# Attention scores on the two halves of the matmul array: two matmuls of 64 rows in place of two of 128 rows with zero-padded queries

## The chip, the cores and the metric

The kernel runs on the eight cores of one Trainium2 chip. Every core has the same program and works on one element of the batch, without any exchange between cores. The metric is the device time in microseconds (us) of the slowest core. TensorE (PE in the rows) does the matmuls and, in an instruction of its own, loads the weights of each (PEld); VectorE is DVE, ScalarE is ACT, GpSimd is POOL, SyncE is SP.

## The reference

The layer normalises its input and adds to it an attention block and a feed-forward block, both fed by the normalised rows. On each core T = 2048 tokens of width C = 1024, H = 16 heads of Dh = 64:

```python
xn = _layernorm(x, axis=-1)
q = (xn @ wq_w.T + wq_b).reshape(B, T, H, Dh)      # k and v likewise
scores = jnp.einsum('bthd,bshd->bhts', q, k) * scale
scores = jnp.where(key_mask, scores, -jnp.inf)
attn = jax.nn.softmax(scores, axis=-1)
out = jnp.einsum('bhts,bshd->bthd', attn, v).reshape(B, T, C)
attn_out = out @ wo_w.T + wo_b
# feed-forward: bit_linear(xn, w1) -> depthwise conv of 3 taps -> silu -> bit_linear(h, w2)
x = x + attn_out + ffn_out
```

The contraction of the scores is over the 64 elements of a head, half of the array's 128 rows.

## The kernel before

**Layout.** Keys and queries are kept transposed, with two heads (a *head pair*, `hp`) on the 128 partitions: head 0 of the pair on partitions 0 to 63, head 1 on 64 to 127. `kT` (named `kroll` in the rows) holds two head pairs of 2048 keys. `qz` holds four query blocks; each is 1024 columns wide: 512 queries of head 0 with zeros on the partitions of head 1, then the same 512 queries of head 1 with zeros on the partitions of head 0. The zeros come from `hmask`, a 128x2 tile of ones and zeros that GpSimd fills at the start (L332).

**The attention loop.** There are `NIT` = 32 iterations (8 head pairs, 4 blocks of 512 queries), and each has `NT` = 16 steps, one for each block of 128 keys: `NSTEP` = 512 steps in all. In a step TensorE runs, in this order (`a_tensor`):

1. `scores(i + 1)` (L519): two matmuls, one for each head, with the same 128 keys as weights and 512 columns moving. Each fills a PSUM bank of its own in `psS`; `psS` holds two steps (`g % 2`). It waits for the exp of two steps back.
2. the *pieces* of a projection job that `place_jobs` put into this step. A job makes a tile of K (`k`, L467), Q (`q`, L476) or V (`v`, L483) in eight accumulating matmuls, or transposes (`t` L489, `x` L495). Jobs go in turn through the two banks of `psQ`.
3. `pv(g)` (L536): eight matmuls of 65 columns that add probabilities times values (and the row sum) into `psV`, with the probabilities as weights.

ScalarE does one exp over 128x1024 a step (`exps`, L423, `psS` to `probs`, five buffers) and from step 16 or so on nothing else. VectorE empties `psQ` (`evac`: L605 for `k`, L613 for `q`, L619 for `v`, L630 for `t`, L633 for `x`), normalises once an iteration (L649, L654), and between these works through the stream of the feed-forward weights (`strm_task`: L665 for the sums of absolute values, L671 to L691 for the quantised x, L705 to L716 for the quantised weights), which is spread over the steps at build time.

**What sets the order.** `place_jobs` gives each step a credit (`cap_full`, `cap_less`) and takes pieces off it at `piece_cost`; a bank of `psQ` counts as free again `evac_steps` steps after the last piece. `evac_us` is what an evacuation is thought to cost VectorE, and decides how many stream tasks a step gets. Nothing here depends on measured times at run time; waits are by semaphores. Outside the step loop, the first 16 tiles (the *head*, steps up to `HS` = 10) mix transposes, the first projections and the first scores; after the attention comes the output projection together with the first feed-forward matmul, and then the rest of the feed-forward block (from about 608 us on), none of which uses `qz`.

Of the kernel before, what the change touches and what calls it, by code (L numbers as in the profile page):

```python
# [9 lines left out]
F32 = mybir.dt.float32  # L10
BF16 = mybir.dt.bfloat16
# [12 lines left out]
NQB = T // QB  # L24
# [12 lines left out]
def _build():  # L37
# [22 lines left out]
    E = st.enter_context  # L60
# [27 lines left out]
    nmr = E(nc.sbuf_tensor("nmr", [128, 16], F32))  # L88
    mvar = E(nc.sbuf_tensor("mvar", [128, 2 * 16], F32))
    mvv = mvar.ap().rearrange("p (t k) -> p t k", k=2)  # L90
    hmask = E(nc.sbuf_tensor("hmask", [128, 2], F32))
    ln_w = E(nc.sbuf_tensor("ln_w", [128, 4 * 4], F32))
    shc = E(nc.sbuf_tensor("shc", [128, 16], F32))
    bst = E(nc.sbuf_tensor("bst", [128, 2 * 12], F32))
# [23 lines left out]
    qbuf = A(nc.sbuf_tensor("qbuf", [128, 2 * 1024], BF16))  # L118
    kT = A(nc.sbuf_tensor("kroll", [128, 2 * 2048], BF16))
    kTv = kT.ap().rearrange("p (s t) -> p s t", s=2)  # L120
    qz = A(nc.sbuf_tensor("qz", [128, 4 * 1024], BF16))
    v_sb = A(nc.sbuf_tensor("v_sb", [128, NT * H * 65], BF16))
    v_v = v_sb.ap().rearrange("p (t h d) -> p t h d", t=NT, h=H)
    probs = A(nc.sbuf_tensor("probs", [128, NP * 1024], BF16))
# [36 lines left out]
    for n in range(NT):  # L161
# [2 lines left out]
    strm_items += [("gap", 0)] + [("z", ch) for ch in range(NW)]  # L164
    part_us = {"w": [1.2], "x": [0.9, 1.2, 0.5, 1.8], "m": [0.3], "gap": [14.0],
               "z": [0.8, 0.8, 0.9]}
    evac_us = {"k": 0.75, "q": 1.2, "v": 0.5, "t": 0.75, "x": 0.65, "m": 1.0}
    norm_us = 1.3

    n_pieces = {"k": 8, "q": 8, "v": 8, "t": 1, "x": 1, "m": 1}  # L170
    last_piece = {k: n - 1 for k, n in n_pieces.items()}
    piece_cost = {"k": 1.0, "q": 1.0, "v": 0.55, "t": 0.3, "x": 0.3, "m": 0.5}
    evac_steps = {"k": 2, "q": 3, "v": 2, "t": 2, "x": 2, "m": 2}
    cap_full = [1.2, 2.4, 2.4, 0.6, 0.6] + [1.8] * 11
    cap_less = [1.0, 2.0, 2.0, 0.4, 0.4] + [1.2] * 11
    due = {}
# [150 lines left out]
    WQST = 16 * (NW // 4)  # L327

    def a_gload(g):
        for h in range(2):  # L330
            for m in range(2):
                g.memset(hmask[64 * m:64 * m + 64, h:h + 1],  # L332
                         1.0 if h == m else 0.0).then_inc(sem("hmask"), 1)
        g.wait_ge(sem("hmask"), 4)
        g.wait_ge(sem("x_l1"), 16)
        g.dma_start(out=wv_sb[:, 0:2048], in_=wv_d[0]).then_inc(sem("wv_l0"), 16)
        gv = [0]

        def dep(instr):
            instr.then_inc(sem("gv"), 1)  # L340
            gv[0] += 1
            g.wait_ge(sem("gv"), gv[0])

        def rsqrt(p):
            i0, i1 = LNG[p]
            cols = slice(i0, i1)
            ve, y, a, b = (ln_w[:, 4 * k:4 * k + i1 - i0] for k in range(4))
            g.wait_ge(sem("ln_v"), i1)
            dep(g.tensor_scalar(ve, mvv[:, cols, 1], EPS, None, OP.add))
            dep(g.tensor_scalar(y.bitcast(I32), ve.bitcast(I32), -0.5, RSEED, OP.mult, OP.add))  # L350
            for r in range(3):
                dep(g.tensor_tensor(a, y, y, OP.mult))
                dep(g.tensor_tensor(b, a, ve, OP.mult))
                dep(g.tensor_scalar(a, b, -0.5, 1.5, OP.mult, OP.add))
                if r < 2:
                    dep(g.tensor_tensor(y, y, a, OP.mult))
            dep(g.tensor_tensor(rstd[:, cols], y, a, OP.mult))
            dep(g.tensor_scalar(negm[:, cols], mvv[:, cols, 0], -1.0, None, OP.mult))
            g.tensor_tensor(nmr[:, cols], negm[:, cols], rstd[:, cols],
                            OP.mult).then_inc(sem("ln_s"), 1)  # L360

        for p in range(len(LNG)):
            rsqrt(p)
            if p == 1:
                g.dma_start(out=wqk[:, 1024:2048], in_=wk_d[0]).then_inc(sem("wk_l0"), 16)
                g.dma_start(out=wqk[:, 0:1024], in_=wq_d[0]).then_inc(sem("wq_l0"), 16)
            if p == 2:
                for dst, src in [(bvc[:], bv_d[:]), (cws[:], cw_d[:]), (cbc[:], cb_d[:]),
                                 (cwe[:], cwe_d[:]), (identf[:], idf_d[:]),
                                 (ones128[:], ones128_d[:])]:  # L370
                    g.dma_start(out=dst, in_=src).then_inc(sem("cst"), 16)
        g.wait_ge(sem("ln_x"), NT - 2)
        g.dma_start(out=wqk[:, 3072:4096], in_=wk_d[1]).then_inc(sem("wk_l1"), 16)
        g.dma_start(out=wqk[:, 2048:3072], in_=wq_d[1]).then_inc(sem("wq_l1"), 16)
        for n in range(1, 4):
            g.dma_start(out=wv_sb[:, n * 2048:(n + 1) * 2048], in_=wv_d[n]).then_inc(
                sem(f"wv_l{n}"), 16)
        for hp in range(2, NHP):
            o = (hp % 2) * 2048
            g.wait_ge(sem("pq_pe"), jidx[("k", hp - 2, 3)] + 1)  # L380
            g.wait_ge(sem("pq_pe"), jidx[("q", 4 * (hp - 2) + 3, 0)] + 1)
            g.dma_start(out=wqk[:, o + 1024:o + 2048], in_=wk_d[hp]).then_inc(  # L382
                sem(f"wk_l{hp % 2}"), 16)
            g.dma_start(out=wqk[:, o:o + 1024], in_=wq_d[hp]).then_inc(
                sem(f"wq_l{hp % 2}"), 16)
# [53 lines left out]
    def a_tensor(t):  # L439
# [63 lines left out]
        def scores(g):  # L503
            it, kc = divmod(g, NT)
            hp = it // NQB
            if 1 <= g < HS:
                t.wait_ge(sem("p_e"), g)
            elif g == HS:
                t.wait_ge(sem("ln_e"), 2 * NT)
                t.wait_ge(sem("p_e"), HS)  # L510
            elif g > HS:
                t.wait_ge(sem("p_e"), g - 1)
            b = 0 if g < HS else g % 2
            if kc == 0:
                t.wait_ge(sem("pq_ev"), jidx[("q", it, 0)] + 1)
            if it % NQB == 0 and kc % 4 == 0:
                t.wait_ge(sem("pq_ev"), jidx[("k", hp, kc // 4)] + 1)
            for hh in range(2):
                mm = t.matmul(psS[:, b * 1024 + hh * 512:b * 1024 + (hh + 1) * 512],  # L519
                              kTv[:, hp % 2, kc * 128:(kc + 1) * 128],  # L520
                              qz[:, (it % 4) * 1024 + hh * 512:(it % 4) * 1024 + (hh + 1) * 512],
                              start=True, stop=True)
            mm.then_inc(sem("p_s"), 1)

# [39 lines left out]
    def a_vector(v):  # L564
# [33 lines left out]
        def evac(job):  # L598
            kind, a, b = job
            ps = slot(job)  # L600
            v.wait_ge(sem("pq_pe"), jidx[job] + 1)
            if kind == "k":
                if a >= 2:
                    v.wait_ge(sem("p_s"), 64 * (a - 1))
                v.tensor_scalar(kTv[:, a % 2, b * 512:(b + 1) * 512], ps, bkc[:, a:a + 1], None,  # L605
                                OP.add).then_inc(sem("pq_ev"), 1)
            elif kind == "q":
                hp, o = a // NQB, (a % 4) * 1024
                if a >= 4:
                    v.wait_ge(sem("p_s"), NT * (a - 3))  # L610
                if a == 0:
                    v.wait_ge(sem("hmask"), 4)
                v.scalar_tensor_tensor(  # L613
                    qz[:, o:o + 1024].rearrange("p (h t) -> p h t", h=2),
                    ps.unsqueeze(1).to_broadcast([128, 2, 512]), bqc[:, hp:hp + 1],
                    hmask[:].unsqueeze(2).to_broadcast([128, 2, 512]),
                    OP.add, OP.mult).then_inc(sem("pq_ev"), 1)
            elif kind == "v":
                ev = v.tensor_scalar(v_v[:, a, 4 * b:4 * b + 4, 0:64],  # L619
                                ps[:, 0:256].rearrange("p (h d) -> p h d", h=4),  # L620
                                keep[:, a:a + 1], None, OP.mult)
                if b == 0:
                    v.tensor_copy(v_v[:, a, :, 64:65],
                                  keep[:, a:a + 1].unsqueeze(1).to_broadcast([128, H, 1])
                                  ).then_inc(sem("pq_ev"), 1)
                else:
                    ev.then_inc(sem("pq_ev"), 1)
            elif kind == "t":
                hp, qb = a // NQB, a % NQB
                v.tensor_scalar(ctxv[:, hp, qb * 512:(qb + 1) * 512], ps, bvc[:, hp:hp + 1], None,  # L630
                                OP.add).then_inc(sem("pq_ev"), 1)
            elif kind == "x":
                v.tensor_copy(xqTv[:, 4 * b:4 * b + 4, a * 128:(a + 1) * 128],  # L633
                              ps.rearrange("p (c t) -> p c t", c=4)).then_inc(sem("pq_ev"), 1)
            else:
                v.tensor_scalar(mw[:], ps[:, 0:2], 1.0 / (C * DF), 1e-5,
                                OP.mult, OP.max).then_inc(sem("pq_ev"), 1)
                v.wait_ge(sem("pq_ev"), jidx[job] + 1)
                v.reciprocal(sw[:], mw[:])
                v.tensor_scalar(cws[:], cws[:], mw[:, 0:1], None, OP.mult)  # L640
                v.tensor_scalar(cwe[:], cwe[:], mw[:, 0:1], None,
                                OP.mult).then_inc(sem("wmv"), 1)
# [703 lines left out]
```

## Time and profile before

| | us |
|---|---|
| time, median of 3 runs (lowest, highest) | 1142.57 (1142.29, 1142.83) |
| profiled execution, span of its slowest core (core 4) | 1140.7 |
| spans of the eight cores | 1134.3 to 1140.7 |
| time less profiled span | 1.9 |
| first and last exp start | 43.4, 606.9 |
| TensorE, VectorE, ScalarE, GpSimd busy | 1065.1, 860.1, 823.6, 239.2 |

The span runs from the first to the last instruction on the core; the time holds what lies around it as well, so a change of the span is taken over to the time as it is. Busy times are the union of an engine's instructions. A matmul's record includes its way through the array, so that records of neighbours overlap, and the rate at which matmuls follow each other is read from start to start. Some matmul records are missing (919 of the 1024 of L519 are there), the weight loads are complete, and so counts of matmuls are taken from the weight loads.

### The profile page before, as it was taken

To read this page: it belongs to the slowest core of one execution; us is meant where nothing else is said; L and a number is where in the kernel's file an instruction comes from. 1 tells how busy PE (TensorE), PEld (TensorE's weight loads), DVE (VectorE), ACT (ScalarE), POOL (GpSimd) and SP (SyncE) were. 2 spreads that over 40 slices of the span, in tenths; PEclk is the share of its full clock that TensorE was granted. 3 is DMA by queue.
4 is the path that set the end of the run, shared out by engine and by line. 5 is a ranking of instruction groups with operands and counts; after the bars stand their busy time and mean duration, and the time that the engine had idled before them with its cause. 6 is when DMAs were issued, how large, how long until landed. Compare 5 with 4: busy or idle time off the path is not lost.

```text
span 1140.7 us, 28133 instructions; the slowest of 8 cores (1134.3 to 1140.7 us)
## 1 busy us (share of the span) xinstructions
PE 1065.1 (93%) x8975; PEld 585.8 (51%) x9138; DVE 860.1 (75%) x1311; ACT 823.6 (72%) x1142; POOL 239.2 (21%) x266
## 2 busy tenths in 40 slices
PE   2789999999999999999889999999999999999998
PEld 1456565565666666565555444434444444444443
DVE  6648888988858888888814777867777777778866
ACT  3789888888999999999996655566666666566200
POOL 3300000000000000000030223233333333332684
PEclk9899999999999999999999999999999999999999
DMA  8666557565626757756480544573444444443352
GB/s 223 196 129 175 180 177 198 184 185 185 187 52 173 204 161 179 206 173 192 146 190 31 168 153 158 164 252 112 148 148 148 149 148 148 149 148 112 111 185 93
DMA packets 84059, 183.05 MB, mean 160 GB/s; under 512 B 24816, under 2 KB 28944, under 8 KB 83920
## 3 DMA queue, kind: packets, MB, share of 16 engines
q1 hardware_dynamic: 79248, 172.52, 49.0%
q0 software_dynamic: 4240, 8.69, 5.1%
q8 instruction: 80, 1.31, 0.5%
q14 instruction: 59, 0.48, 0.2%
q10 hardware_dynamic: 432, 0.04, 0.0%
HBM read 164.44 MB, written 25.17 MB: 166 GB/s over the span
## 4 chain that ended last, share of the span: by engine, by line
PE 72%; ACT 11%; issue 6%; DVE 6%; DMA 3%; POOL 1%; SPq 0%; ACTq 0%; DVEq 0%; another core or an unknown queue 0%; POOLq 0%
PE psC L940 17%; PE psA L958 16%; PE psS L519 12%; ACT probs L423 10%; PE psV L536 7%; PE psA L926 5%; PE psQ L467 4%; PE psQ L483 4%; PE psQ L476 3%; PE psC L958 2%; DMA xhead<-x 1%; DVE wsum L665 1%; DVE amw L1105 1%; PE psS L451 1%; PE psQ L495 1%
## 5 line engine op out<-in xcount | busy, mean ns | idle before, releaser
L423 ACT ACTIVATE probs<-psS 128x1024 bf16<-128x1024 f32 x512 | 506.3, 1023 | 42.4 <-PE psS L519 27.0
L519 PE MATMUL psS<-qz,kroll 128*128 128x512 bf16 x919 | 281.6, 378 | 17.2 <-ACT probs L423 7.0
L940 PE MATMUL psC<-xqT,w1q_sb 128*128 128x512 bf16 x986 | 237.4, 379 | 2.0
L536 PEld LDWEIGHTS psV<-v_sb,probs 128*128 128x128 bf16 x4096 | 185.0, 97 | 80.3 <-issue 4.1
L958 PE MATMUL psA<-w2q_sb,hq 128*128 128x512 fp8e4 x896 | 214.0, 381 | 8.8 <-DVE hq L1131 6.3
L844 POOL TENSOR_TENSOR h_act<-h_act,shb_sb 128x512 f32<-128x512 f32 x128 | 165.5, 1298 | 226.2 <-DVE hq L1131 199.8
L536 PE MATMUL psV<-v_sb,probs 128*128 128x65 bf16 x4096 | 199.5, 193 | 3.0 <-DVE cn L654 1.9
L940 PEld LDWEIGHTS psC<-xqT,w1q_sb 128*128 128x128 fp8e4 x1024 | 98.7, 98 | 115.4 <-issue 1.0
L1089 DVE SCALAR_TENSOR_TENSOR u_sb<-psC,cws,u_sb 128x511 f32<-128x511 f32 x128 | 95.8, 749 | 79.3 <-ACT u_sb L869 58.0
L958 PEld LDWEIGHTS psA<-w2q_sb,hq 128*128 128x128 bf16 x896 | 87.2, 98 | 117.3 <-issue 15.4
L863 ACT ACTIVATE u_sb<-psC,edge,cws 128x1 f32<-128x1 f32 x96 | 33.8, 352 | 125.8 <-PE psC L940 125.8
L869 ACT ACTIVATE u_sb<-psC,cws 128x511 f32<-128x511 f32 (+1 forms) x128 | 87.3, 682 | 28.1 <-PE psX L950 28.1
L1092 DVE SCALAR_TENSOR_TENSOR u_sb<-psC,cws,u_sb 128x511 f32<-128x511 f32 x128 | 96.0, 750 | 13.3
L1131 DVE TENSOR_SCALAR hq<-h_act,meff,meffneg 128x512 bf16<-128x512 f32 x128 | 87.6, 691 | 21.0 <-POOL h_act L844 13.4
L886 ACT ACTIVATE h_act<-u_sb,cbc 128x512 f32<-128x512 f32 x128 | 92.2, 720 | 0.0
L519 PEld LDWEIGHTS psS<-qz,kroll 128*128 128x128 bf16 x1024 | 67.9, 98 | 36.5 <-issue 31.5
L483 PE MATMUL psQ<-wv_sb,xnT 128*128 128x256 bf16 x512 | 81.9, 275 | 1.6 <-ACT xnT L413 0.7
L382 POOL DMA_DIRECT2D wqk<-wk_t x6 | 3.2, 531 | 379.7 <-PE psQ L476 379.7
L467 PE MATMUL psQ<-xnT,wqk 128*128 128x512 bf16 x251 | 78.6, 385 | 3.1 <-DVE v_sb L619 2.5
L895 ACT ACTIVATE ab<-h_act 128x512 f32<-128x512 f32 x128 | 80.0, 626 | 0.1
L476 PE MATMUL psQ<-xnT,wqk 128*128 128x512 bf16 x247 | 78.2, 378 | 0.8 <-DVE xqT L633 0.4
L665 DVE TENSOR_REDUCE wsum<-strm 128x1 f32<-128x1024 f32 x64 | 76.2, 1210 | 1.6 <-DMA strm<-w_t 1.6
(106 smaller groups left out, 1026.6 us busy)
## 6 DMA issues: line engine op xcount, KB each, us to landing
strm<-w_t SPq DMA_DIRECT2D x128, 512.0 KB, 4.6
w2q_sb<-w2q_stage SPq DMA_DIRECT2D x112, 256.0 KB, 2.7
w1q_sb<-w1q_stage SPq DMA_DIRECT2D x64, 256.0 KB, 3.0
xhead<-x SPq DMA_DIRECT2D x16, 512.0 KB, 6.8
strm<-x SPq DMA_DIRECT2D x16, 512.0 KB, 5.1
xarea<-x SPq DMA_DIRECT2D x16, 512.0 KB, 6.2
res_stage<-xarea SPq DMA_DIRECT2D x16, 512.0 KB, 3.2
xarea<-res_stage SPq DMA_DIRECT2D x16, 512.0 KB, 5.7
```

The source lines that it names most:

```text
L423: s.activation(out=probs[:, (i % NP) * 1024:(i % NP + 1) * 1024], in_=psS[:, b * 1024:(b + 1) * 1024], func=AF.Exp, scale=0.125, bias=-B0) ...
L467: mm = t.matmul(ps, wqk[:, o:o + 128], xnTv[:, p, b * 512:(b + 1) * 512], start=(p == 0), stop=(p == 7))
L476: mm = t.matmul(ps, wqk[:, o:o + 128], xnTv[:, p, qb * 512:(qb + 1) * 512], start=(p == 0), stop=(p == 7))
L483: mm = t.matmul(ps[:, 0:256], xnTv[:, p, a * 128:(a + 1) * 128], wv_sb[:, b * 2048 + p * 256:b * 2048 + (p + 1) * 256], start=(p == 0), st ...
L519: mm = t.matmul(psS[:, b * 1024 + hh * 512:b * 1024 + (hh + 1) * 512], kTv[:, hp % 2, kc * 128:(kc + 1) * 128], qz[:, (it % 4) * 1024 + hh ...
L536: mm = t.matmul(psV[:, hh * 512 + qt * 65:hh * 512 + (qt + 1) * 65], probs[:, o:o + 128], v_v[:, kc, 2 * hp + hh, :], start=(kc == 0 and q ...
L844: g.tensor_tensor(h_unit(r), h_unit(r), shb_unit(r), OP.mult).then_inc(sem("f_qa"), 1)
L886: s.activation(out=h_act[:, o:o + 512], in_=u_sb[:, (g % 3) * 512:(g % 3 + 1) * 512], func=AF.Silu, bias=cbc[:, jc:jc + 1]).then_inc(sem(" ...
L940: mm = t.matmul(mbank(g), w1q_sb[:, o + cc * 256:o + cc * 256 + 128], xqTv[:, cc, tb * 512:tb * 512 + 512], start=(cc == 0), stop=(cc == N ...
L958: return t.matmul(gbank(k, j), hq[:, o:o + 128], w2q_sb[:, w:w + 512], start=(jc == 0), stop=(jc == NJC - 1))
L1089: v.scalar_tensor_tensor(ua[:, 1:512], ps[:, 0:511], cws[:, jc * 3:jc * 3 + 1], ua[:, 1:512], OP.mult, OP.add).then_inc(sem("f_o2"), 1)
L1092: v.scalar_tensor_tensor(ua[:, 0:511], ps[:, 1:512], cws[:, jc * 3 + 2:jc * 3 + 3], ua[:, 0:511], OP.mult, OP.add).then_inc(sem("f_cv"), 1)
```

## The change

The queries are no longer padded: `qT` holds four blocks of 512 columns, with both heads' queries in the same columns on their own 64 partitions. The matmul of a head takes 64 rows of keys as weights and 64 rows of queries as moving data, from partitions 0 to 63 for the first head and 64 to 127 for the second, and so each uses one half of the array's rows. Its output is as before: 128 keys by 512 queries, in a PSUM bank of its own. The evacuation of a `q` job becomes the same instruction as that of a `k` job, over 512 columns; `hmask` and its four memsets go. Two numbers of the planner are changed to fit: `evac_us["q"]` 1.2 to 0.75 and `evac_steps["q"]` 3 to 2.

```diff
-    qz = A(nc.sbuf_tensor("qz", [128, 4 * 1024], BF16))
+    qT = A(nc.sbuf_tensor("qT", [128, 4 * 512], BF16))
...
-    evac_us = {"k": 0.75, "q": 1.2, "v": 0.5, "t": 0.75, "x": 0.65, "m": 1.0}
+    evac_us = {"k": 0.75, "q": 0.75, "v": 0.5, "t": 0.75, "x": 0.65, "m": 1.0}
...
-    evac_steps = {"k": 2, "q": 3, "v": 2, "t": 2, "x": 2, "m": 2}
+    evac_steps = {"k": 2, "q": 2, "v": 2, "t": 2, "x": 2, "m": 2}
...
-        for h in range(2):
-            for m in range(2):
-                g.memset(hmask[64 * m:64 * m + 64, h:h + 1],
-                         1.0 if h == m else 0.0).then_inc(sem("hmask"), 1)
-        g.wait_ge(sem("hmask"), 4)
...
             for hh in range(2):
+                rows = slice(64 * hh, 64 * hh + 64)
                 mm = t.matmul(psS[:, b * 1024 + hh * 512:b * 1024 + (hh + 1) * 512],
-                              kTv[:, hp % 2, kc * 128:(kc + 1) * 128],
-                              qz[:, (it % 4) * 1024 + hh * 512:(it % 4) * 1024 + (hh + 1) * 512],
+                              kTv[rows, hp % 2, kc * 128:(kc + 1) * 128],
+                              qT[rows, (it % 4) * 512:(it % 4) * 512 + 512],
                               start=True, stop=True)
...
-                if a == 0:
-                    v.wait_ge(sem("hmask"), 4)
-                v.scalar_tensor_tensor(
-                    qz[:, o:o + 1024].rearrange("p (h t) -> p h t", h=2),
-                    ps.unsqueeze(1).to_broadcast([128, 2, 512]), bqc[:, hp:hp + 1],
-                    hmask[:].unsqueeze(2).to_broadcast([128, 2, 512]),
-                    OP.add, OP.mult).then_inc(sem("pq_ev"), 1)
+                v.tensor_scalar(qT[:, o:o + 512], ps, bqc[:, hp:hp + 1], None,
+                                OP.add).then_inc(sem("pq_ev"), 1)
```

The planner's two numbers move pieces between steps. On TensorE, in the fifth iteration or so of the attention loop, this stood in a row before (`psQ` takes the pieces, `psS` the scores, `psV` the product with the values):

```order
L483 MATMUL psQ<-wv_sb,xnT 128x256 x3
L536 MATMUL psV<-v_sb,probs 128x65 x8
L519 MATMUL psS<-qz,kroll 128x512 x2
L483 MATMUL psQ<-wv_sb,xnT 128x256 x3
L536 MATMUL psV<-v_sb,probs 128x65 x8
L519 MATMUL psS<-qz,kroll 128x512 x2
L483 MATMUL psQ<-wv_sb,xnT 128x256 x4
```

and this stands there now:

```order
L514 MATMUL psS<-qT,kroll 128x512 x2
L483 MATMUL psQ<-identb_s,cn 128x128 x4
L477 MATMUL psQ<-wv_sb,xnT 128x256 x3
L531 MATMUL psV<-v_sb,probs 128x65 x8
L514 MATMUL psS<-qT,kroll 128x512 x2
L477 MATMUL psQ<-wv_sb,xnT 128x256 x2
L531 MATMUL psV<-v_sb,probs 128x65 x8
```

The transpose of `cn` has come some steps earlier and the pieces of V are cut otherwise; in both orders each pair of score matmuls stands between matmuls of 128 rows, with one pair a step.

On VectorE the evacuation of a `q` job in an early iteration, with the stream tasks around it, was

```order
L613 SCALAR_TENSOR_TENSOR qz<-psQ,bqc,hmask 128x1024
L671 TENSOR_SCALAR strm<-strm,negm,rstd 128x1024
L649 RECIPROCAL rden<-psV 128x8
L654 TENSOR_TENSOR cn<-psV,rden 128x4x64 x2
L675 TENSOR_REDUCE tiny<-strm 128x1
```

and is

```order
L661 TENSOR_SCALAR strm<-strm,negm,rstd 128x1024
L606 TENSOR_SCALAR qT<-psQ,bqc 128x512
L665 TENSOR_REDUCE tiny<-strm 128x1
L639 RECIPROCAL rden<-psV 128x8
L644 TENSOR_TENSOR cn<-psV,rden 128x4x64 x2
```

The `q` evacuation has half the columns and stands one stream task later; a stream task has moved ahead of the normalisation.

## Rows read from the trace of the kernel before

**Rows 1.** Busy time by stretch: the attention loop in three parts

```profile
core 4: us, PE busy (x) PEld busy (x) DVE busy (x) ACT busy (x) POOL busy (x), PEclk, DMA share, GB/s
100.00:300.00 200.00, 191.25 (x2265) 120.87 (x2306) 176.92 (x255) 179.05 (x182) 3.18 (x6) 1.00 0.63 186
300.00:500.00 200.00, 196.37 (x2317) 124.22 (x2357) 157.84 (x247) 189.45 (x191) 3.17 (x6) 1.00 0.62 164
500.00:608.00 108.00, 96.94 (x1176) 59.33 (x1196) 63.97 (x97) 105.82 (x110) 11.52 (x11) 1.00 0.60 162
```

**Rows 2.** Groups by line, whole span: the scores, the exp, the q and k evacuations

```profile
L423 ACT ACTIVATE probs<-psS 128x1024 bf16<-128x1024 f32 x512 | 506.3, 1023 | 42.4 <-PE psS L519 27.0 <-issue 0.5 <-PE psV L536 0.3
L519 PE MATMUL psS<-qz,kroll 128*128 128x512 bf16 x919 | 281.6, 378 | 17.2 <-ACT probs L423 7.0 <-issue 2.7
L519 PEld LDWEIGHTS psS<-qz,kroll 128*128 128x128 bf16 x1024 | 67.9, 98 | 36.5 <-issue 31.5
L613 DVE SCALAR_TENSOR_TENSOR qz<-psQ,bqc,hmask 128x1024 bf16<-128x1024 f32 x32 | 41.0, 1282 | 22.7 <-PE psQ L476 21.9 <-remote 0.7
L605 DVE TENSOR_SCALAR kroll<-psQ,bkc 128x512 bf16<-128x512 f32 x32 | 24.0, 749 | 20.0 <-PE psQ L467 19.3 <-remote 0.6
```

**Rows 3.** Groups by line, weight loads alone, 300 to 500 us

```profile
L536 PEld LDWEIGHTS psV<-v_sb,probs 128*128 128x128 bf16 x1523 | 69.1, 97 | 27.8
L519 PEld LDWEIGHTS psS<-qz,kroll 128*128 128x128 bf16 x382 | 25.0, 98 | 8.8 <-issue 7.3
L483 PEld LDWEIGHTS psQ<-wv_sb,xnT 128*128 128x128 bf16 x192 | 18.2, 97 | 13.2
L476 PEld LDWEIGHTS psQ<-xnT,wqk 128*128 128x128 bf16 x98 | 9.4, 97 | 11.0
L467 PEld LDWEIGHTS psQ<-xnT,wqk 128*128 128x128 bf16 x96 | 8.9, 96 | 10.8 <-issue 2.2
L489 PEld LDWEIGHTS psQ<-identb_s,cn 128*128 128x128 bf16 x48 | 3.6, 97 | 3.0 <-issue 0.4
```

**Rows 4.** Timeline of TensorE: start us, us, what [idle before]

```profile
303.08 0.59 PE L519 MATMUL psS<-qz,kroll 128*128 128x512 bf16 x2
303.51 0.60 PE L483 MATMUL psQ<-wv_sb,xnT 128*128 128x256 bf16 x4
303.95 0.41 PE L536 MATMUL psV<-v_sb,probs 128*128 128x65 bf16 x8
...
565.11 0.66 PE L536 MATMUL psV<-v_sb,probs 128*128 128x65 bf16 x16
565.61 0.59 PE L519 MATMUL psS<-qz,kroll 128*128 128x512 bf16 x2
```

**Rows 5.** Groups by line, weight loads of the scores, 100 to 300 us

```profile
L519 PEld LDWEIGHTS psS<-qz,kroll 128*128 128x128 bf16 x360 | 24.1, 98 | 7.7 <-issue 5.9
```

**Rows 6.** Groups by line, weight loads of the scores, 500 to 608 us

```profile
L519 PEld LDWEIGHTS psS<-qz,kroll 128*128 128x128 bf16 x216 | 13.8, 96 | 17.5 <-issue 16.4
```

**Rows 7.** Timeline of ScalarE late in the attention loop

```profile
561.39 30.89 ACT L423 ACTIVATE probs<-psS 128x1024 bf16<-128x1024 f32 x32 [0.16 <-PE psS L519]
592.62 15.33 ACT L423 ACTIVATE probs<-psS 128x1024 bf16<-128x1024 f32 x16 [0.34 <-PE psV L536]
```

**Rows 8.** Timeline of both parts of TensorE after a pause

```profile
560.61 0.13 PEld L519 LDWEIGHTS psS<-qz,kroll 128*128 128x128 bf16 x2 [0.44 <-issue]
560.64 0.59 PE L519 MATMUL psS<-qz,kroll 128*128 128x512 bf16 x2 [0.34 <-ACT probs L423]
```

**Rows 9.** Waits of TensorE by releaser, 80 to 608 us (us, times, longest)

```profile
PE psS L519 <- ACT probs L423: 6.2, 22, 0.5
PE psQ L467 <- DVE v_sb L619: 2.5, 4, 1.0
PE psV L536 <- DVE cn L654: 1.9, 2, 1.1
```

More of the change, by code:

```diff
@@ L90, in _build @@
     mvv = mvar.ap().rearrange("p (t k) -> p t k", k=2)
-    hmask = E(nc.sbuf_tensor("hmask", [128, 2], F32))
     ln_w = E(nc.sbuf_tensor("ln_w", [128, 4 * 4], F32))
@@ L607, in evac @@
             elif kind == "q":
-                hp, o = a // NQB, (a % 4) * 1024
+                hp, o = a // NQB, (a % 4) * 512
                 if a >= 4:
                     v.wait_ge(sem("p_s"), NT * (a - 3))
-                if a == 0:
-                    v.wait_ge(sem("hmask"), 4)
-                v.scalar_tensor_tensor(
-                    qz[:, o:o + 1024].rearrange("p (h t) -> p h t", h=2),
-                    ps.unsqueeze(1).to_broadcast([128, 2, 512]), bqc[:, hp:hp + 1],
-                    hmask[:].unsqueeze(2).to_broadcast([128, 2, 512]),
-                    OP.add, OP.mult).then_inc(sem("pq_ev"), 1)
+                v.tensor_scalar(qT[:, o:o + 512], ps, bqc[:, hp:hp + 1], None,
+                                OP.add).then_inc(sem("pq_ev"), 1)
             elif kind == "v":
```

## The prediction

> **What bounds the kernel now.** I read the busy times by stretch first, then the groups by line, and last the timelines of single steps, since the question is what a step of the attention loop costs on each engine. The attention loop runs to 608 us; nothing after it reads the queries. Three stretches of it differ [rows 1]. From 300 to 500 us TensorE is busy 196.4 of 200 us and ScalarE 189.5; from 100 to 300 they are at 191.3 and 179.1, with VectorE at 176.9; from 500 to 608 TensorE has 11.1 us idle and ScalarE only 2.2. The granted clock is 1.00 in all three, which is the level of 2.4 GHz.
>
> Since a matmul's record is longer than its turn, the true load of TensorE is made from turns. Two score matmuls start at 303.08 and the next work at 303.51, so a matmul of 512 columns takes 0.216 us; four of 256 columns take 0.44, or 0.11 each; sixteen of 65 columns take 0.50, or 0.031 each [rows 4]. For the transposes of 128 columns I take a quarter of 0.216, an estimate. With the counts of [rows 3]: 382 x 0.216 = 82.5 for the scores, 1523 x 0.031 = 47.2 for the product with the values, 192 x 0.11 = 21.1, 194 x 0.216 = 41.9 and 48 x 0.054 = 2.6 for the pieces: 195.3 of 200 us. TensorE is full in this stretch, and 191 steps (382 / 2) take 1.047 us each. The stretch before has 180 steps [rows 5], 1.11 us each; the last has 108 [rows 6], 1.00 each; 512 less these, 33, lie ahead of 100 us.
>
> Just beside it stands ScalarE. Thirty-two exps in a row take 30.89 us, sixteen 15.33 [rows 7]; with one record of 1.02 [rows 2] taken off, that is 0.96 us from one exp to the next. So no step can be shorter than 0.96 us, whatever TensorE does, and the last stretch is there already within 0.04 us.
>
> **The change part by part.**
>
> *The pair of score matmuls.* Each uses half of the rows, and their outputs go to different PSUM banks, as before. If the two halves run side by side, the pair takes one turn and not two. I add the load of the second weights ahead of the second matmul: the row after a pause has a weight load at 560.61 and its matmul at 560.64 [rows 8], 0.03 us. The saving is 0.216 - 0.031 = 0.185 us a step. No row shows two matmuls at once, so the saving has bounds of nothing (one after the other) and 0.216; I take 0.185, because the operands and the banks of the two are disjoint.
>
> *The way into the half-array form and back.* All other matmuls of the loop use 128 rows, and the score pair stands between them once a step, so that there are two switches a step, 512 x 2 in all. No row shows a switch. Below, it is bounded by nothing. Above, it is bounded by a full stop: the last matmul must leave the array before the next one may load. Its record of 0.378 us [rows 2] against its turn of 0.216 leaves 0.162 us of way through the array that neighbours hide today, and the first weight load would add 0.031 [rows 8], 0.193 together. I take 0.162: the array empties, and the weights come in behind it. That is 0.324 us a step, and the net is 0.324 - 0.185 = +0.139 us. The two cancel where a switch costs 0.185 / 2 = 0.093 us; this is the number on which the sign hangs.
>
> The Trainium skill, in TensorEngine Tiling (Array Packing), section Tiling Modes, Key Properties, says that changing the tiling mode, and not just the tile, drains TensorE. It speaks against this change; no run here shows a drain so far, and the rows show only what one would expose. By that rule the sum is the one below; without it the sum would be that of the first rival. The page TensorE: Matmul & The Clock Gate, Part 3, states that matmuls in different row groups start about 4 ns apart, by which the saving would be 0.21 us a step, 0.03 more than I take.
>
> *The sum.* 100 to 300 us: 180 x 0.139 = 25.0, less some 4 of the 8.8 us that TensorE is idle there. 300 to 500: 191 x 0.139 = 26.5, with only 3.6 us idle and almost none of it to be had back, so 26.5. 500 to 608: 108 x 0.139 = 15.0, of which the 11.1 us of idle take up all but 4. The head: 33 x 0.139 = 4.6. Together 21 + 26.5 + 4 + 4.6 = 56 us. On the profiled span, 1140.7 + 56 = 1197; on the time, 1142.6 + 56 = 1198.6, and I say 1198. With the upper bound of a switch the step gains 0.386 - 0.185 = 0.201 and the same sum is 36 - 4 + 38.4 + 11 + 6.6 = 88, or 1231.
>
> *The evacuation of q.* 32 of 1.282 become 32 of 0.749, that of the same form in `k` [rows 2]: 17 us less on VectorE. At TensorE's pace nothing waits for it: the waits of TensorE for VectorE from 80 to 608 us come to 2.5 and 1.9 us in their two largest rows, and neither is behind this evacuation [rows 9]. I count nothing; with the cover gone (a full VectorE in the first stretch) it would be worth at most the 5.9 us of the 11 evacuations there, an estimate from 16 steps an iteration.
>
> *The planner's two numbers* put a bank back into turn one step earlier and shift stream tasks by a step or so. The pieces are the same in number. Their shifts can undo or add waits of the size of [rows 9], so +-3 us, counted as nothing. *hmask*: four memsets on GpSimd at the start, ahead of a load that waits for the second x tile anyway; nothing, and at worst their 0.5 us.
>
> *What is behind the slower step.* The exps wait for the scores, the products with the values for the exps, so all three engines stretch together. ScalarE, now idle 10.6 of 200 us from 300 on, would be idle some 37. The DMA of weights has more time, not less. After 608 us all is unchanged.
>
> **The rivals.**
>
> *The switch is short, and the pair overlaps: faster.* Then TensorE's load falls by up to 0.185 a step and the exp sets the pace, at 0.96. From 300 to 500 that is 191 x 0.96 = 183.4, so 16.6 us are to be had; from 100 to 300, 172.8, so 27.2 us, though VectorE with 176.9 - 5.9 = 171.0 of work is then as full as ScalarE; from 500 on 4.3, and about 3 in the head. That is 51 at most; with a quarter lost to the coupling of three full engines, 40, or 1103. It decides below about 0.05 us a switch (0.185 - 0.09 that the exp leaves, halved); from there to 0.093 the gain shrinks to nothing. For it speaks that weights are loaded behind running matmuls today (both loads of the pair are over by 560.74, while the first matmul runs [rows 8]); against, that the switch concerns the wiring of the rows, which no overlap in these rows has tried.
>
> *Break-even*, a switch of 0.07 to 0.11: 1142 with 20 either way.
>
> *No overlap, no stop.* The hardware runs the halves one after the other, as today: 1142 less up to 3 for the lighter VectorE. The change then doesn't do what it says.
>
> *No overlap, and a stop*: +0.324 a step, 58 + 62 + 35 + 11 less 19 of idle, 147, or 1290.
>
> *The clock falls.* At 1.2 GHz, TensorE's turns double; even with the pair at one turn (about 0.83 us of load a step at 2.4 GHz, so 1.66) the 479 steps from 100 us on would take 795 and not 508, over 1400. The granted clock of 1.00 with TensorE nearly full speaks against it.
>
> **How the numbers follow.** A stop of the order of the array's passage 0.42; the short switch 0.26; break-even 0.12, a third of it each way and a third within the bound; no overlap without a stop 0.07, no overlap with one 0.09; the clock 0.02; something else slower 0.02. Under 0.2%, some 2.3 us, a measurement of this kernel can't tell from no change. Faster: 0.26 + 0.04 = 0.30. Same: 0.07 + 0.04, less a little of the former, 0.10. Slower: 0.60. For eight in ten the range begins at the faster rival's 1103 less 1 and ends at 1240, just above the upper bound of the full stop; it leaves out the two dear cases. The likeliest case alone spans 1175 to 1231.
>
> **What would show it.** Right: from 300 to 500 us a step of about 1.19 us; the starts of the two score matmuls 0.03 us or less apart; between the second's start and the next matmul 0.37 us or more, and as much between the last product with the values and the first score matmul; ScalarE waiting for L514. Wrong on the overlap: starts 0.216 apart. Wrong on the switch: the next matmul 0.25 us after the pair began, ScalarE without gaps at 0.96 a step, and the attention loop over by 570 us. The clock would show in the granted clock. The prediction fails above all if a switch costs less than 0.093 us.

## The result and the profile after

The changed kernel took 1127.93 us (median of 4 runs, 1127.57 to 1128.75) against 1142.7 of before in the same series: a ratio of 0.987, with a 95% interval of 0.9854 to 0.9885. It is faster by 14.8 us, where 1198 was forecast. The slowest core's span went from 1140.7 to 1125.6 us; the last exp starts at 590.4 instead of 606.9, and so the whole gain lies in the attention loop. In some executions the cores of one or both dies show a lower granted clock and take some per cent longer; every ratio here leaves these executions out, while the medians given with the experiments hold them and lie up to 0.8 us higher for it.

The busy times by stretch, of the slowest core (core 2; before it was core 4), against [rows 1]:

```profile
core 2: us, PE busy (x) PEld busy (x) DVE busy (x) ACT busy (x) POOL busy (x), PEclk, DMA share, GB/s
100.00:300.00 200.00, 195.97 (x2389) 115.77 (x2388) 177.07 (x260) 182.73 (x187) 2.71 (x6) 1.00 0.71 192
300.00:500.00 200.00, 199.52 (x2399) 114.99 (x2396) 154.76 (x254) 190.63 (x196) 3.63 (x6) 1.00 0.65 166
```

The weight loads of the scores count the steps, against [rows 3, 5]; first 100 to 300 us:

```profile
L514 PEld LDWEIGHTS psS<-qT,kroll 64*128 64x128 bf16 x372 | 18.0, 92 | 19.0 <-issue 10.4
```

and 300 to 500 us:

```profile
L514 PEld LDWEIGHTS psS<-qT,kroll 64*128 64x128 bf16 x390 | 19.0, 92 | 18.4 <-issue 9.3
```

That is 186 and 195 steps where 180 and 191 stood, or 1.075 and 1.026 us a step. The clock is 1.00 as before. From 300 to 500 us TensorE is busy from end to end, by its records, and still the steps are shorter.

The groups of the exp, the scores and the two evacuations, against [rows 2]:

```profile
L417 ACT ACTIVATE probs<-psS 128x1024 bf16<-128x1024 f32 x512 | 497.5, 1031 | 34.3 <-PE psS L514 21.4
...
L514 PE MATMUL psS<-qT,kroll 64*128 64x512 bf16 x1024 | 199.6, 385 | 10.9 <-ACT probs L417 9.7
...
L600 DVE TENSOR_SCALAR kroll<-psQ,bkc 128x512 bf16<-128x512 f32 x32 | 24.0, 751 | 21.7 <-PE psQ L461 21.4
...
L606 DVE TENSOR_SCALAR qT<-psQ,bqc 128x512 bf16<-128x512 f32 x32 | 23.9, 748 | 19.1 <-PE psQ L470 19.1
```

Busy plus idle of the exp's group is 531.8 us and was 548.7. About half of the 16.9 us less is idle time (42.4 to 34.3), the other half is busy time (506.3 to 497.5): an exp whose scores are there early starts while the record of the one before still runs, and so costs less than its 1.03.

The timeline of TensorE, against [rows 4]:

```profile
303.41 0.39 PE L514 MATMUL psS<-qT,kroll 64*128 64x512 bf16 x2
303.73 0.61 PE L461 MATMUL psQ<-xnT,wqk 128*128 128x512 bf16 x2
304.17 0.41 PE L531 MATMUL psV<-v_sb,probs 128*128 128x65 bf16 x8
304.51 0.39 PE L514 MATMUL psS<-qT,kroll 64*128 64x512 bf16 x2
304.84 0.61 PE L461 MATMUL psQ<-xnT,wqk 128*128 128x512 bf16 x2
305.28 0.41 PE L531 MATMUL psV<-v_sb,probs 128*128 128x65 bf16 x8
305.62 0.39 PE L514 MATMUL psS<-qT,kroll 64*128 64x512 bf16 x2
```

and its weight loads:

```profile
303.40 0.10 PEld L514 LDWEIGHTS psS<-qT,kroll 64*128 64x128 bf16 x2
303.73 0.11 PEld L461 LDWEIGHTS psQ<-xnT,wqk 128*128 128x128 bf16 x2 [0.23 <-issue]
303.96 0.50 PEld L531 LDWEIGHTS psV<-v_sb,probs 128*128 128x128 bf16 x8
304.51 0.10 PEld L514 LDWEIGHTS psS<-qT,kroll 64*128 64x128 bf16 x2
```

Four things are to be seen. Both score matmuls fit into 0.39 us, the length of one (0.385): they run side by side, and their starts in the trace are 3 to 5 ns apart. The next matmul starts 0.32 to 0.33 us after the pair and not 0.216: the way back costs about 0.105. From the first of eight products with the values to the next score matmul it takes 0.34, and took 0.25: the way in costs 0.09 to 0.10. And no weight load runs ahead over a switch: it starts with its matmul, and two matmuls of 512 columns behind a switch take 0.44 and not 0.43.

A wait of TensorE can hide behind a record, since a record is longer than its turn. Before the change, in the trace of the same core as [rows 4]:

```profile
446.03 0.41 PE L536 MATMUL psV<-v_sb,probs 128*128 128x65 bf16 x8
446.44 0.59 PE L519 MATMUL psS<-qz,kroll 128*128 128x512 bf16 x2
...
447.30 0.41 PE L536 MATMUL psV<-v_sb,probs 128*128 128x65 bf16 x8
447.55 0.60 PE L519 MATMUL psS<-qz,kroll 128*128 128x512 bf16 x2
```

The second time eight products take 0.25 us, the first time 0.41, and no idle time is noted. So I also counted what each start lies behind its turn (with the price of a switch taken off), from 80 to 590 us, where it is over 0.022 us, as a mean over the six cores of each run whose records are complete or almost so. These sums are estimates:

| | ahead of score matmuls: us, times | ahead of pieces and products with the values: us |
|---|---|---|
| before | 19.9, 117 | 9.6 |
| plan_only | 20.4, 123 | 9.0 |
| full_rows | 22.6, 128 | 4.5 |
| halves_alone | 10.0, 51 | 12.6 |
| halves_oldplan | 11.1, 57 | 8.9 |
| halves_heavy | 10.5, 55 | 12.1 |
| dve_after | 11.0, 58 | 9.9 |
| the changed kernel | 11.6, 60 | 7.5 |
| evac_first | 10.3, 53 | 13.5 |
| late_ready | 20.8, 137 | 5.9 |

The labels are those of the experiments below. A score matmul waits for the exp of two steps back, a piece for a bank of `psQ`.

### The profile page after: what moved, and what is told of

It is laid out like the page before. It is cut to its first block, busy times and chain, and to the rows that moved or that the text cites. A ratio compares the mean times of both kernels' runs of the same rounds, so it can differ in the third digit from the quotient of the medians.

```text
span 1125.6 us, 28290 instructions; the slowest of 8 cores (1120.3 to 1125.6 us)
## 1 busy us (share of the span) xinstructions
PE 1059.7 (94%) x9138; PEld 555.4 (49%) x9138; DVE 847.7 (75%) x1311; ACT 815.0 (72%) x1142; POOL 239.6 (21%) x262
## 4 chain that ended last, share of the span: by engine, by line
PE 78%; ACT 8%; DVE 6%; issue 5%; DMA 2%; POOL 1%; SPq 0%; DVEq 0%; ACTq 0%; POOLq 0%
PE psC L930 17%; PE psA L948 16%; PE psS L514 11%; PE psV L531 8%; ACT probs L417 6%; PE psQ L470 5%; PE psQ L461 5%; PE psQ L477 5%; PE psA L916 5%; PE psC L948 2%; DMA xhead<-x 1%; DVE amw L1095 1%; PE psQ L489 1%; PE psQ L483 1%; PE psS L445 1%
## 5 line engine op out<-in xcount | busy, mean ns | idle before, releaser
L417 ACT ACTIVATE probs<-psS 128x1024 bf16<-128x1024 f32 x512 | 497.5, 1031 | 34.3 <-PE psS L514 21.4
L930 PE MATMUL psC<-xqT,w1q_sb 128*128 128x512 bf16 x1024 | 241.0, 379 | 0.0
L531 PEld LDWEIGHTS psV<-v_sb,probs 128*128 128x128 bf16 x4096 | 179.7, 97 | 63.8 <-issue 18.2
L514 PE MATMUL psS<-qT,kroll 64*128 64x512 bf16 x1024 | 199.6, 385 | 10.9 <-ACT probs L417 9.7
L948 PEld LDWEIGHTS psA<-w2q_sb,hq 128*128 128x128 bf16 x896 | 86.9, 98 | 116.0 <-issue 13.5
L470 PE MATMUL psQ<-xnT,wqk 128*128 128x512 bf16 x256 | 83.3, 385 | 0.1
L514 PEld LDWEIGHTS psS<-qT,kroll 64*128 64x128 bf16 x1024 | 51.1, 92 | 63.0 <-issue 41.9
L461 PE MATMUL psQ<-xnT,wqk 128*128 128x512 bf16 x256 | 79.4, 389 | 0.3 <-DVE xqT L623 0.2
```

Of the source, the lines that this page charges most:

```text
L417: s.activation(out=probs[:, (i % NP) * 1024:(i % NP + 1) * 1024], in_=psS[:, b * 1024:(b + 1) * 1024], func=AF.Exp, scale=0.125, bias=-B0) ...
L461: mm = t.matmul(ps, wqk[:, o:o + 128], xnTv[:, p, b * 512:(b + 1) * 512], start=(p == 0), stop=(p == 7))
L470: mm = t.matmul(ps, wqk[:, o:o + 128], xnTv[:, p, qb * 512:(qb + 1) * 512], start=(p == 0), stop=(p == 7))
L531: mm = t.matmul(psV[:, hh * 512 + qt * 65:hh * 512 + (qt + 1) * 65], probs[:, o:o + 128], v_v[:, kc, 2 * hp + hh, :], start=(kc == 0 and q ...
L930: mm = t.matmul(mbank(g), w1q_sb[:, o + cc * 256:o + cc * 256 + 128], xqTv[:, cc, tb * 512:tb * 512 + 512], start=(cc == 0), stop=(cc == N ...
L948: return t.matmul(gbank(k, j), hq[:, o:o + 128], w2q_sb[:, w:w + 512], start=(jc == 0), stop=(jc == NJC - 1))
```

## Experiments

All times are medians; each ratio is to the kernel before, run beside it on the same chip, with a 95% interval. The first four experiments share a chip, so do the next three, and the three after these; evac_first ran on a chip of its own. Across chips ratios are compared, not times.

**plan_only**: the planner's numbers alone, in the kernel before.

```diff
-    evac_us = {"k": 0.75, "q": 1.2, ...
+    evac_us = {"k": 0.75, "q": 0.75, ...
-    evac_steps = {"k": 2, "q": 3, ...
+    evac_steps = {"k": 2, "q": 2, ...
```

> The kernel before with the planner's two numbers of the change alone (evac_us and evac_steps of q); the matmuls and the evacuation of q stay as they were. Theory 1 (the gain comes from the score pair being ready 0.21 us sooner, at nearly the same load of TensorE): no change, 1142.6 within 3 us. Theory 2 (the gain comes from the planner's other order): most of the gain is here, 1130 to 1135.

Measured: 1144.69, ratio 1.0017 (1.0007 to 1.0027). The new plan makes nothing faster by itself; with the matmuls and the evacuation of before it costs about 2 us. Theory 2 falls.

**halves_oldplan**: the changed kernel with these two numbers put back.

> The changed kernel with the planner's two numbers of before. Theory 1: the whole gain stays, 1126 to 1130. Theory 2: it is lost, 1138 or more.

Measured: 1128.42, ratio 0.9892 (0.9876 to 0.9907). The gain stays, whatever the plan.

**full_rows**: the changed kernel, matmuls over all rows.

```diff
-                rows = slice(64 * hh, 64 * hh + 64)
+                rows = slice(0, 128)
```

> The changed kernel with both score matmuls over all 128 rows of keys and unpadded queries (each then holds the sum over two heads, which is not what the reference computes); no switch, no overlap, the light evacuation of q and the new plan kept. Theory 1: the gain is gone, 1139 to 1143. Theory 2, or a gain by the lighter VectorE: 1128 to 1134.

Measured: 1138.6, ratio 0.9968 (0.9952 to 0.9984). Its exp group:

```profile
L417 ACT ACTIVATE probs<-psS 128x1024 bf16<-128x1024 f32 x512 | 505.5, 1023 | 37.5 <-PE psS L514 21.3 <-issue 1.2 <-PE psV L531 0.4
```

The time is just below what theory 1 gave. plan_only differs from it in the matmuls' data, the evacuation of q and `hmask` alone, and against it the ratio is 0.005 lower (6 us): part of the gain is the light evacuation, which theory 1 had not allowed for. The rest, 0.9968 to 0.987 or 11 us, needs the halves. With them the exp's idle time waiting for scores is the same (21.3 and 21.4), but its busy time falls from 505.5 to 497.5, and TensorE's waits ahead of score matmuls fall from 22.6 to 11.6 us.

**late_ready**: the exp released later, the work of TensorE unchanged (the edit is abridged, with comments added).

```diff
-            mm.then_inc(sem("p_s"), 1)          # second score matmul
+            if ready:
+                mm.then_inc(sem("p_s"), 1)
...
+            elif late:                          # in piece(), the first of a step
+                mm.then_inc(sem("p_s"), 1)
```

> The changed kernel; in the 236 steps of 512 where a piece that is neither first nor last of its job follows the scores, the exp is released by that piece and not by the second score matmul, 0.2 to 0.3 us later. TensorE's work and order are unchanged. Theory 1: about half or more of the gain is lost, 1134 to 1142. If only TensorE's load counted (theory 3): 1128 as the changed kernel, within 2 us.

Measured: 1139.11, ratio 0.997 (0.9958 to 0.9981), some 11 us slower than the changed kernel.

```profile
L417 ACT ACTIVATE probs<-psS 128x1024 bf16<-128x1024 f32 x512 | 496.0, 1028 | 46.8 <-PE psS L516 13.2 <-PE psQ L461 11.2 <-PE psQ L477 6.1
L516 PE MATMUL psS<-qT,kroll 64*128 64x512 bf16 x1024 | 200.4, 385 | 18.0 <-ACT probs L417 16.9
```

The exp now waits for the pieces that release it, and its idle time is 46.8 instead of 34.3. TensorE in turn waits longer for the exp: 16.9 us instead of 9.7 by its records, and 20.8 instead of 11.6 from start to start. So the moment at which scores are ready has a price of its own, at the same matmuls in the same order. In the trace the release is later in 236 of 512 steps, by 0.32 us or, behind a piece of V, 0.21, which is 70 us in all, and it cost 11: an estimate of 0.16 us for each us.

**halves_alone**: the kernel before with only the score matmuls on halves, from the padded queries.

```diff
+                rows = slice(64 * hh, 64 * hh + 64)
...
-                              kTv[:, hp % 2, kc * 128:(kc + 1) * 128],
-                              qz[:, (it % 4) * 1024 + hh * 512: ...
+                              kTv[rows, hp % 2, kc * 128:(kc + 1) * 128],
+                              qz[rows, (it % 4) * 1024 + hh * 512: ...
```

> The kernel before with only the score matmuls changed to 64 rows of the still zero-padded queries: the evacuation of q, hmask and the plan are those of before. Theory 1 (ready sooner at equal load): two thirds of the gain, 1130 to 1134, since the unpadded matmuls of 128 rows with the light evacuation and the new plan ran in 1138.6 and the new plan alone cost about 2. If the gain of the halves exists only together with the light evacuation: 1138 or more.

Measured: 1135.16, ratio 0.9936 (0.9911 to 0.9961). Faster by 7 us by itself, about half of the whole; a little less than expected. TensorE's waits ahead of score matmuls fall by as much as in the changed kernel (19.9 to 10.0), but those ahead of pieces and products grow (9.6 to 12.6).

**one_half**: the changed kernel with both matmuls on the same half.

```diff
-                rows = slice(64 * hh, 64 * hh + 64)
+                rows = slice(0, 64)
```

> The changed kernel with both score matmuls on rows 0 to 63 (the second head's scores are then those of the first): the two switches a step stay, the overlap goes. Theory: the two starts are 0.216 us apart, 512 x 0.213 = 109 us more load on TensorE, of which some 20 are absorbed by its idle time: 1205 to 1225. If half-array matmuls follow each other at once whatever their rows: 1128.

Measured: 1236.12, ratio 1.0833 (1.0811 to 1.0854). Its timeline:

```profile
299.77 0.60 PE L514 MATMUL psS<-qT,kroll 64*128 64x512 bf16 x2
300.30 0.60 PE L461 MATMUL psQ<-xnT,wqk 128*128 128x512 bf16 x2
300.74 0.41 PE L531 MATMUL psV<-v_sb,probs 128*128 128x65 bf16 x8
301.08 0.60 PE L514 MATMUL psS<-qT,kroll 64*128 64x512 bf16 x2
```

The pair takes 0.53 us to the next matmul: 0.216 twice, and the same 0.10 for the way back. The way in is again 0.34 from the start of the products. So the switches are there without the overlap, and the overlap is what pays for them. The time is above the expected range, and the windows show a reason:

```profile
600.00:650.00 50.00, 48.94 (x512) 22.05 (x509) 32.42 (x51) 45.88 (x47) 4.33 (x8) 1.00 0.58 146
650.00:700.00 50.00, 48.33 (x346) 20.45 (x347) 3.78 (x10) 33.14 (x33) 7.02 (x3) 0.54 0.37 91
700.00:750.00 50.00, 49.53 (x333) 23.80 (x332) 34.84 (x60) 28.39 (x53) 7.06 (x3) 0.98 0.42 117
```

From 650 to 700 us the granted clock is 0.54, mostly the level of 1.2 GHz. About 23 us of the excess are this (50 x 0.46), an estimate; 1236 less 23 is 1213, inside the range.

**more_load**: two more products of 65 columns a step, on TensorE alone.

```diff
+                    if qt == 3:
+                        t.matmul(psV[:, hh * 512 + 260:hh * 512 + 325],
+                                 probs[:, o:o + 128], v_v[:, kc, 2 * hp + hh, :],
+                                 start=False, stop=(kc == NT - 1), skip_group_check=True)
```

> The changed kernel with two more matmuls of 65 columns a step, ahead of the last product with the values of each head, into columns of psV that nobody reads: 0.062 us more load a step, 32 in all. If TensorE's load sets the pace of the first 400 steps: 1149 to 1158. If the exp alone did: 1128 to 1133.

Measured: 1153.62, ratio 1.0099 (1.0082 to 1.0115): 32 us of load cost about 26, or 0.8 us for each. TensorE still sets the pace after the change, and the exp alone does not. The added products also stand ahead of the next scores and make them later, so that this run does not tell load from readiness.

**dve_after, halves_heavy, after_again**: what the light evacuation is worth on the halves. dve_after gives VectorE most of its old load back, behind the hand-over (the memset took 0.485 us, where the evacuation had become 0.534 shorter):

```diff
                 v.tensor_scalar(qT[:, o:o + 512], ps, bqc[:, hp:hp + 1], None,
                                 OP.add).then_inc(sem("pq_ev"), 1)
+                v.memset(pad[:], 0.0)
```

halves_heavy is halves_alone with `evac_us["q"]` 0.75 and `evac_steps["q"]` 2.

> The changed kernel with a memset of 128x512 f32 (about 0.55 us) on VectorE behind each evacuation of q, after its semaphore: VectorE has the load of before again, the queries and the bank are still handed over early. If the light evacuation helps by giving the bank and the queries back sooner: 1128, as the changed kernel. If it helps by the time that it leaves VectorE for what is queued behind it: 1132 to 1136.

> Score matmuls of 64 rows and the new plan, with the padded queries and the heavy evacuation of q (1.28 us) of before. With what the light evacuation was worth on 128 rows (full_rows against plan_only, 6 us): 1134. If the evacuation is only worth something with 128 rows: 1128 to 1130.

> The changed kernel once more, on the chip of dve_after and halves_heavy, for their comparison: 1128 within 1.5 us.

Measured: dve_after 1130.13, ratio 0.9893 (0.9873 to 0.9912); halves_heavy 1133.32, 0.9918 (0.9898 to 0.9938); after_again 1127.4, 0.9868 (0.9849 to 0.9886). The light evacuation is worth 6 us here as well, on medians. dve_after lies between the two, so that both the earlier hand-over and VectorE's time may have a part, but its interval touches both neighbours': how the 6 us divide stays open. From start to start TensorE's waits ahead of pieces and products lie between as well: 12.1, 9.9 and 7.5 us.

**evac_first**: each step's evacuations ahead of its stream tasks on VectorE.

```diff
-            for kind, n, part in step_strm[i]:
-                strm_task(kind, n, part)
             for job in step_jobs[i]:
                 evac(job)
+            for kind, n, part in step_strm[i]:
+                strm_task(kind, n, part)
```

> The changed kernel with VectorE taking the evacuations of a step ahead of the stream tasks of that step, so that banks of psQ come back sooner where VectorE is behind, and VectorE waits where it is ahead. Early hand-over was worth some microseconds in the evacuation of q. If hand-over is still what TensorE lacks: 1122 to 1126. If VectorE's waiting costs as much: 1127 to 1132.

Measured: 1135.14, ratio 0.9923 (0.99 to 0.9947), slower than the changed kernel and worse than either range. TensorE waits longer ahead of pieces and products (13.5 us against 7.5). The likely reason, not tested by itself: VectorE, which keeps its order, now waits for the pieces of the step before it starts a stream task, and does the tasks that used to fill this wait later. No version here beats the changed kernel.

## Why the prediction was wrong

*What bounds the kernel*: right as to the engine, since what more_load adds on TensorE costs 0.8 us for each us. But "TensorE is full" left out waits that its records hide: some 20 us ahead of score matmuls from 80 to 590 us, where [rows 9] lists 6.2 up to 608 us.

*The step that failed* is the price of a switch, "I take 0.162: the array empties, and the weights come in behind it". There is a stop at every switch, and the weights do come in behind it, but it costs 0.09 to 0.10 on the way in and about 0.105 on the way back, 0.20 us a step and not 0.324. Where a record without a switch reaches 0.162 us into its neighbour's, one ahead of a switch still reaches 0.07 into it (0.385 against 0.319), so that a switch exposes less than all of the 0.162; whether the array is empty by then no record shows, as the ends are modelled. The Trainium skill, in TensorEngine Tiling (Array Packing), Tiling Modes, Key Properties, says that a change of the tiling mode drains TensorE. The trace agrees as far as it goes: both switches have their gap of 0.10, and no weight load crosses them.

*The saving of the pair* was mis-sized the other way: 0.185 was taken, and 0.21 is had, since the second weight load does not hold up the second matmul. The Trainium skill, in TensorE: Matmul & The Clock Gate, Part 3, gives some 4 ns between matmuls of different row groups; the trace agrees, with two in 0.39 us where one takes 0.385.

*The net load* is then 0.20 + 0.01 (the neighbour behind a switch) - 0.21: about nothing, where +0.139 stood. The text's own point of balance, 0.093 a switch, is close to what was measured (0.09 to 0.105), so that by its working the break-even rival should have come true, at 1142. Its sign of failure, a switch of less than 0.093, did not even appear. The kernel became faster all the same, since two terms were missing. That 1128 lies between the 1102 and 1240 of the prediction is luck: the lower part of that range was there for a step at the pace of the exp, 0.96 us, which did not come (1.03 to 1.08 from 100 to 500 us).

*Missing: when the scores are ready.* Two score matmuls one after the other are done 0.59 us after the first starts [rows 4], two side by side after 0.39. The way in takes 0.10 of these 0.2 us back, so that the scores are ready about 0.1 us earlier in a step, at the same load. I counted TensorE's load and not this. ScalarE has 0.96 of each step's 1.05 and is fed through two buffers; scores that come early let an exp end early, and the score matmul that waits for it two steps on waits less. That the moment counts is shown by late_ready: with the load untouched, later release costs 11 us, and most of the waits ahead of score matmuls are back. At its price 512 x 0.1 us are worth about 8 us, an estimate. The halves are worth 7 us on the old plan (halves_alone), and 11 on the new (plan_only to halves_heavy, and full_rows to the changed kernel), with intervals that overlap; in all three pairs TensorE waits some 10 us less ahead of score matmuls.

*Mis-sized: the evacuation of q*, counted at nothing because no large wait for it stood in [rows 9]. It is worth 5 to 6 us in all three pairs: plan_only 1.0017 to full_rows 0.9968, halves_alone 0.9936 to halves_oldplan 0.9892, halves_heavy 0.9918 to 0.9868. In the same pairs TensorE's waits ahead of pieces and products fall by 4.5, 3.7 and 4.6 us. The rows name other evacuations for them (`v_sb` and `cn` in [rows 9]); VectorE works in order, so a shorter evacuation of q lets those behind it end sooner as well. That this is how it works was not tested by itself. The text's bound, "at most the 5.9 us", was the better number.

*The plan*: nothing within 3 us was right; 2 us slower with the padded matmuls, and about as much faster with the halves, where the intervals overlap.

*Hmask*: nothing, as taken; no run tests it by itself.

*The clock*: 1.00 in the changed kernel, as was taken. one_half shows that the granted clock can fall in this loop: 0.54 from 650 to 700 us.

*Slips in the working*: among the signs, 0.37 us "as much" between the last product with the values and the first score matmul does not follow from a switch of 0.162, which gives 0.031 + 0.162 = 0.19; 0.127 was measured. And a quarter off the faster rival's 51 us leaves 38, not 40. Neither bears on the forecast.

The parts add up, as the differences between the runs' ratios: the plan +0.002, the light evacuation -0.005, the halves -0.010, together -0.013.

## What to carry to other kernels

Two matmuls of 64 rows on the two halves do run at once, but a pair that stands alone between matmuls of 128 rows pays some 0.2 us for the way in and back, which is all that a pair of 512 columns saves. Several pairs behind each other would pay it once, if buffers allow it; no run here tries that. Between two engines that are both nearly full, count not only the load but when each result is ready: here the load stayed the same, and 0.1 us a step of earlier scores was worth 7 to 11 us. A short wait hides behind a matmul's record, so read waits of TensorE from start to start. And a wait is named after the evacuation that ended last, not after a long one ahead of it; bound an edit of a nearly full engine by its time, not by the waits that name it.

## What was not expected of the hardware

In one_half the granted clock of all eight cores fell, to 0.53 to 0.57 as a mean from 650 to 700 us. On core 7, in stretches of ten us (TensorE busy, granted clock, DMA share, GB/s):

```profile
640.00:650.00 10.00, 9.72 (x111) 1.00 0.72 92
650.00:660.00 10.00, 9.12 (x76) 0.71 1.03 226
660.00:670.00 10.00, 10.00 (x70) 0.50 0.79 225
...
690.00:700.00 10.00, 9.68 (x76) 0.50 0.01 2
700.00:710.00 10.00, 10.00 (x64) 0.90 0.00 0
```

TensorE was 97% busy by its records in the ten us before, 91% in the ten in which the clock fell to the level of 1.2 GHz, and 95 to 100% while it stayed there. What it did before was the end of the attention loop, where no pieces are left: score matmuls on one half of the array, one after the other, the products of 65 columns, and two switches a step.

```profile
646.14 0.59 PE L514 MATMUL psS<-qT,kroll 64*128 64x512 bf16 x2
646.66 0.42 PE L531 MATMUL psV<-v_sb,probs 128*128 128x65 bf16 x8
647.05 0.59 PE L514 MATMUL psS<-qT,kroll 64*128 64x512 bf16 x2
```

The changed kernel's last steps have the same products and switches, TensorE less busy (15.1 of 20 us from 560 to 580), and keep 1.00. What exactly the clock answered to was not tried.
